# A cap moved from VectorE to GpSimd in a fused decoder layer, with a new instruction order in its loop

### Which function is being tuned?

```python
# stage 1, per channel
diff  = softplus(-f_pre) - softplus(-i_pre)          # f_pre, i_pre, h_pre = x @ W.T + b
log_f = -softplus(diff);  log_i = -softplus(-diff)
log_tilde_h = where(h_pre >= 0, log(relu(h_pre) + 0.5), -softplus(-h_pre))
h = exp(scan of log_f and log_i + log_tilde_h);  x = layernorm(x + h)
# stage 2: gated attention of x over ctx;  x = layernorm(x + head_norm(attention))
# stage 3: x = layernorm(x + x @ (W + lora).T + b)
```

### Which lines change?

The cap `a_cap` leaves VectorE's list and goes to GpSimd's, where it waits for the same semaphore, does the same operation and releases the same semaphore. GpSimd also counts a semaphore (`set_apart`) between the wait and the operation. In the setup the caps are put among GpSimd's subtractions `a_diff`; in `step` they stand at four places. The lists of TensorE, ScalarE and VectorE in `step` are reordered; the last step (`end`) is as before, and so is the setup apart from the caps.

```diff
 # VectorE
-            def a_cap(q, c):
-                dve.wait_ge(e_ready, q * CH + (c + 1))
-                V.tensor_scalar(soft[:, c % 2, 2, :], soft[:, c % 2, 2, :], CAP, None, ALU.min).then_inc(e_capped, 1)
 # GpSimd
+            def a_cap(q, c):
+                pool.wait_ge(e_ready, q * CH + (c + 1))
+                set_apart(pool, pool_passed)
+                G.tensor_scalar(soft[:, c % 2, 2, :], soft[:, c % 2, 2, :], CAP, None, ALU.min).then_inc(e_capped, 1)
...
 # GpSimd, step
+                if a:
+                    a_cap(q + 1, 1)
                 if f:
                     b_add(q - 1, 1)
                 if a:
                     a_diff(q + 1, 1)
                 b_mask(q, 0, 0)
+                if a:
+                    a_cap(q + 1, 2)
                 b_mask(q, 0, 1)
...
                 b_mask(q, 0, 3)
                 if a:
+                    a_cap(q + 1, 3)
                     a_diff(q + 1, 3)
...
                 b_mask(q, 1, 3)
                 b_add(q, 0)
                 if turn:
+                    a_cap(q + 2, 0)
                     a_diff(q + 2, 0)
 # TensorE, step (one of many places)
                     a_product(q + 1, 1, 0, 0, xb)
                     a_product(q + 1, 1, 0, 1, xb)
+                    a_product(q + 1, 1, 1, 0, xb)
                     a_product(q + 1, 1, 0, 2, xb)
                     a_product(q + 1, 1, 0, 3, xb)
                     a_product(q + 1, 1, 2, 0, xb)
                     a_product(q + 1, 1, 2, 1, xb)
-                    a_product(q + 1, 1, 1, 0, xb)
...
 # VectorE, step (one of many places)
+                b_head_norm(q, 0, steps_b)
                 b_weights(q, 1, 4, xb)
+                if f:
+                    f_shift3(q - 1)
                 b_weights(q, 1, 5, xb)
-                if f:
-                    f_shift3(q - 1)
-                b_head_norm(q, 0, steps_b)
```

More of the change, by code:

```diff
@@ L896, in step @@
                     a_product(q + 1, 1, 1, 2, xb)
+                    a_product(q + 1, 1, 1, 3, xb)
+                    a_product(q + 1, 2, 0, 0, xb)
+                    a_product(q + 1, 2, 0, 1, xb)
                 b_turn_x1(q, 0, xb)
-                if a:
-                    a_product(q + 1, 1, 1, 3, xb)
                 b_turn_x1(q, 1, xb)
                 if a:
-                    a_product(q + 1, 2, 0, 0, xb)
-                    a_product(q + 1, 2, 0, 1, xb)
                     a_product(q + 1, 2, 0, 2, xb)
@@ L912, in step @@
                     a_product(q + 1, 2, 1, 1, xb)
+                    a_product(q + 1, 2, 2, 0, xb)
                     a_product(q + 1, 2, 1, 2, xb)
-                    a_product(q + 1, 2, 1, 3, xb)
                 b_gates_x1(q, xb)
                 if a:
-                    a_product(q + 1, 3, 0, 0, xb)
+                    a_product(q + 1, 2, 1, 3, xb)
                 b_turn_gates(q)
                 if a:
-                    a_product(q + 1, 2, 2, 0, xb)
                     a_product(q + 1, 2, 2, 1, xb)
                     a_product(q + 1, 2, 2, 2, xb)
+                    a_product(q + 1, 2, 2, 3, xb)
                 b_cumulate(q)
                 if a:
+                    a_product(q + 1, 3, 0, 0, xb)
                     a_product(q + 1, 3, 0, 1, xb)
-                    a_product(q + 1, 3, 0, 2, xb)
                 b_rows(q)
                 if a:
-                    a_product(q + 1, 2, 2, 3, xb)
+                    a_product(q + 1, 3, 0, 2, xb)
+                    a_product(q + 1, 3, 1, 0, xb)
                 if f:
@@ L938, in step @@
                 if a:
-                    a_product(q + 1, 3, 1, 0, xb)
                     a_product(q + 1, 3, 1, 1, xb)
-                    a_product(q + 1, 3, 0, 3, xb)
+                    a_product(q + 1, 3, 1, 2, xb)
                 if f:
@@ L951, in step @@
                 if a:
-                    a_product(q + 1, 3, 1, 2, xb)
+                    a_product(q + 1, 3, 1, 3, xb)
                 b_spread_max(q, 0, 0)
                 if a:
-                    a_product(q + 1, 3, 1, 3, xb)
+                    a_product(q + 1, 3, 0, 3, xb)
                 b_scores(q, 0, 0, xb)
@@ L964, in step @@
                     f_last(q - 1, 1, 0, xb)
+                b_scores(q, 0, 1, xb)
+                b_spread_max(q, 0, 2)
+                if f:
                     f_last(q - 1, 1, 1, xb)
                     f_last(q - 1, 1, 2, xb)
-                b_spread_max(q, 0, 2)
-                b_scores(q, 0, 1, xb)
-                if f:
                     f_last(q - 1, 1, 3, xb)
@@ L974, in step @@
                 b_scores(q, 0, 2, xb)
+                b_spread_max(q, 0, 3)
+                if a:
+                    a_product(q + 1, 3, 2, 2, xb)
                 b_values(q, 0, 0, xb)
-                b_spread_max(q, 0, 3)
+                if a:
+                    a_product(q + 1, 3, 2, 3, xb)
                 if turn:
                     a_turn_x(q + 2, 0, xb)
+                b_values(q, 0, 1, xb)
+                if turn:
                     a_turn_x(q + 2, 1, xb)
-                b_values(q, 0, 1, xb)
                 b_values(q, 0, 2, xb)
                 b_values(q, 0, 3, xb)
+                if turn:
+                    a_product(q + 2, 0, 0, 0, xb)
                 b_scores(q, 0, 3, xb)
-                if a:
-                    a_product(q + 1, 3, 2, 2, xb)
-                    a_product(q + 1, 3, 2, 3, xb)
+                b_values(q, 0, 4, xb)
+                b_values(q, 0, 5, xb)
+                if turn:
+                    a_turn_x(q + 2, 2, xb)
                 b_spread_max(q, 1, 0)
                 if turn:
-                    a_turn_x(q + 2, 2, xb)
-                b_values(q, 0, 4, xb)
-                if turn:
                     a_turn_x(q + 2, 3, xb)
-                b_values(q, 0, 5, xb)
+                    a_product(q + 2, 0, 1, 0, xb)
                 b_values(q, 0, 6, xb)
-                if turn:
-                    a_product(q + 2, 0, 0, 0, xb)
                 b_values(q, 0, 7, xb)
@@ L999, in step @@
                     a_product(q + 2, 0, 0, 1, xb)
+                b_spread_max(q, 1, 1)
                 b_scores(q, 1, 0, xb)
-                b_spread_max(q, 1, 1)
                 if f:
@@ L1006, in step @@
                 b_spread_max(q, 1, 2)
+                b_scores(q, 1, 1, xb)
                 if f:
                     f_last(q - 1, 2, 3, xb)
-                    f_last(q - 1, 3, 0, xb)
-                b_scores(q, 1, 1, xb)
                 if turn:
                     a_product(q + 2, 0, 0, 2, xb)
+                b_spread_max(q, 1, 3)
                 if f:
+                    f_last(q - 1, 3, 0, xb)
                     f_last(q - 1, 3, 1, xb)
-                if turn:
-                    a_product(q + 2, 0, 2, 0, xb)
+                    f_last(q - 1, 3, 2, xb)
                 if a:
                     a_turn_hidden(q + 1, 0, xb)
-                b_spread_max(q, 1, 3)
                 if f:
-                    f_last(q - 1, 3, 2, xb)
                     f_last(q - 1, 3, 3, xb)
                 if turn:
-                    a_product(q + 2, 0, 1, 0, xb)
+                    a_product(q + 2, 0, 1, 1, xb)
+                    a_product(q + 2, 0, 0, 3, xb)
+                    a_product(q + 2, 0, 2, 0, xb)
+                    a_product(q + 2, 0, 1, 2, xb)
+                    a_product(q + 2, 0, 1, 3, xb)
+                b_values(q, 1, 0, xb)
                 b_scores(q, 1, 2, xb)
[L1026 to L1029, removed]
+                b_values(q, 1, 1, xb)
+                b_values(q, 1, 2, xb)
                 if a:
                     a_turn_hidden(q + 1, 1, xb)
[L1032 to L1035, removed]
+                b_values(q, 1, 3, xb)
                 if a:
@@ L1038, in step @@
                 if turn:
-                    a_product(q + 2, 0, 1, 3, xb)
                     a_product(q + 2, 0, 2, 1, xb)
-                b_values(q, 1, 3, xb)
+                    a_product(q + 2, 0, 2, 2, xb)
                 if a:
@@ L1044, in step @@
                 if turn:
-                    a_product(q + 2, 0, 2, 2, xb)
                     a_product(q + 2, 0, 2, 3, xb)
+                b_values(q, 1, 4, xb)
                 b_scores(q, 1, 3, xb)
-                b_values(q, 1, 4, xb)
                 b_values(q, 1, 5, xb)
@@ L1426, in step @@
                     b_head_rstd(q - 1, 1, steps_f)
-                b_split_hi(q, 0, xb, "x1T")
                 if a:
                     a_exp(q + 1, 1, 1)
+                    a_soft(q + 1, 1, 1)
+                b_split_hi(q, 0, xb, "x1T")
                 b_split_hi(q, 1, xb, "x1T")
                 if a:
-                    a_soft(q + 1, 1, 1)
                     a_soft(q + 1, 1, 2)
@@ L1435, in step @@
                 b_split_hi(q, 2, xb, "x1T")
+                b_split_hi(q, 3, xb, "x1T")
                 if a:
-                    a_soft(q + 1, 2, 0)
-                b_split_hi(q, 3, xb, "x1T")
+                    a_exp_diff(q + 1, 0)
```

(107 more changed lines are left out.)

### Where does the old version spend its time?

The page is one execution under the profiler, slowest core; times in us unless marked ns, Lnnn a source line. Parts: engine busy times, 40 slices in busy tenths (PEclk is TensorE's granted clock), DMA queues, the critical chain, the costliest instruction groups (busy, mean ns, idle before and its releaser), DMA issues. The chain is left out here.

```text
span 1267.0 us, 25939 instructions
## 1 busy us (share of the span) xinstructions
PE 1204.1 (95%) x8400; PEld 748.2 (59%) x8400; DVE 1044.8 (82%) x2865; ACT 1035.0 (82%) x2200; POOL 370.7 (29%) x434
## 2 busy tenths in 40 slices
PE   7998899999999999999999999999999999998685
PEld 4355556666665756666565656666565666655562
DVE  4665889889898988889898888979888897988665
ACT  5876698888979798998989899898989889796455
POOL 4122333233223323322332232232233233223140
PEclk9998999999999999999999999999999999999697
DMA  7210201212030121203012121202112120110101
GB/s 247 65 44 1 76 25 51 84 51 83 0 118 15 50 83 50 83 12 121 0 50 82 50 83 32 100 0 73 59 50 83 50 83 0 61 39 18 50 1 66
DMA packets 65505, 72.52 MB, mean 57 GB/s; under 512 B 5827, under 2 KB 38595, under 8 KB 65466
## 3 DMA queue, kind: packets, MB, share of 16 engines
q1 hardware_dynamic: 63882, 72.02, 17.3%
q10 hardware_dynamic: 1584, 0.01, 0.1%
HBM read 55.24 MB, written 16.78 MB: 57 GB/s over the span
## 5 line engine op out<-in xcount | busy, mean ns | idle before, releaser
L601 PE MATMUL bank<-xT_hi,w_hi 128*128 128x512 f16 x768 | 292.7, 381 | 4.8 <-DVE cand L1702 2.2
L602 PE MATMUL bank<-xT_lo,w_hi 128*128 128x512 f16 x768 | 291.9, 380 | 0.0
L603 PE MATMUL bank<-xT_hi,w_lo 128*128 128x512 f16 x768 | 291.8, 380 | 0.0
L2263 POOL TENSOR_SCALAR_AFFINE_SELECT dec<-dec 128x256 f32<-128x256 f32 x256 | 110.2, 454 | 515.6 <-ACT dec L1244 515.5
L1811 DVE SCALAR_TENSOR_TENSOR wts<-bank,dec 128x384 f32<-128x384 f32 x256 | 132.1, 548 | 48.1 <-PE bank L713 25.0
L1242 ACT ACTIVATE dec<-bank,a_tok 128x256 f32<-128x256 f32 x256 | 121.7, 475 | 52.3 <-PE bank L697 52.3
L2279 POOL TENSOR_TENSOR hn<-hn,normw_bc 128x1024 f32<-128x1024 f32 x31 | 73.5, 2371 | 238.2 <-DVE hn L1864 238.2
L603 PEld LDWEIGHTS bank<-xT_hi,w_lo 128*128 128x128 f16 x768 | 75.2, 98 | 91.4 <-issue 1.1
L1184 ACT ACTIVATE soft<-soft 128x512 f32<-128x512 f32 x192 | 118.9, 627 | 7.8 <-DVE soft L1684 3.7
L601 PEld LDWEIGHTS bank<-xT_hi,w_hi 128*128 128x128 f16 x768 | 80.6, 105 | 71.4 <-DVE splus L1705 7.6
L2252 POOL TENSOR_TENSOR fgate<-splus 128x512 f32<-128x512 f32 x64 | 81.7, 1276 | 105.3 <-DVE splus L1705 105.3
(11 more groups left out here) (188 smaller groups left out, 2857.7 us busy)
## 6 DMA issues: line engine op xcount, KB each, us to landing
x_in<-in_x_dram SPq DMA_DIRECT2D x16, 1024.0 KB, 6.6
x_res<-in_x_dram SPq DMA_DIRECT2D x16, 1024.0 KB, 7.3
ctx_v<-in_ctx_dram SPq DMA_DIRECT2D x64, 256.0 KB, 3.2
out_dram<-y SPq DMA_DIRECT2D x15, 1024.0 KB, 6.0
x<-in_L_attn_W_f_dram SPq DMA_DIRECT2D x1, 1024.0 KB, 5.9
y<-in_L_attn_W_i_dram SPq DMA_DIRECT2D x1, 1024.0 KB, 11.1
hid<-in_L_attn_W_h_dram SPq DMA_DIRECT2D x1, 1024.0 KB, 13.7
y<-in_L_ffn_W_dram SPq DMA_DIRECT2D x1, 1024.0 KB, 13.2
```

The lines of the kernel that those rows point to most:

```text
L601: pe.matmul(to[:, :], hi, xT_hi[:, part, :], start=(part == 0), stop=False)
L602: pe.matmul(to[:, :], hi, xT_lo[:, part, :], start=False, stop=False)
L603: mm = pe.matmul(to[:, :], lo, xT_hi[:, part, :], start=False, stop=(part == CH - 1))
L2263: last = G.affine_select(out=diag, in_=diag, compare_op=ALU.is_ge, fill=0.0, base=0, pattern=[[0, 2], [1, P]], channel_multiplier=-1)
```

### How fast was the old version?

| what | value |
|---|---|
| median of 3 runs | 1269.47 us (1268.85 to 1271.43) |
| profiled execution: its own time / span | 1269.25 us / 1267.0 us |
| TensorE (PE) busy | 1204.1 us, 95% |
| VectorE (DVE) busy | 1044.8 us, 82% |
| ScalarE (ACT) busy | 1035.0 us, 82% |
| GpSimd (POOL) busy | 370.7 us, 29% |
| TensorE's granted clock, mean | 0.979 of full |

### Did it help?

Change in run time: +8.0%.

The changed kernel takes 1371.64 us (1369.55 to 1373.9, 4 runs) against 1269.16 us for the kernel before, measured beside it: a ratio of 1.0804, with a 95% interval of 1.0779 to 1.0829. It is slower by about 102 us.

A forecast was written before the change was run, and what follows sets the result against it. TensorE was taken to bound the kernel where the change acts; steady loop -2 to +2 us plus first steps and last loop step -4 to +3 us gave about -1 us: 1268.2 us, range 1260 to 1277.

The forecast's parts named there:

- steady loop -2 to +2 us: Steady stretch of 922 us: TensorE idles only 5.2 us there, so the change shifts the time by -2 to +2 us.
- the way to be slower: Cap stuck behind masks or the addition: PSUM bank emptied late, TensorE waits 0.8 us in 14 steps, 11 us, ending at 1280.
- the gap that was named for it: On GpSimd, between the residual addition's end at 661.0 us and the subtraction at 664.3 us: 3.3 us that takes the cap.
- first steps and last loop step: TensorE's idle time at 64 to 140 us and partly at 1140 to 1200 us: a change of -4 to +3 us.

### Why was the prediction wrong: the loop's place in the code?

**What the loop is bound by.** The prediction said that TensorE bounds the loop, since it was busy for 916.76 us of 922 us, so that little could be won. That held: with the new order and without instruction fetches the loop did 5429 matmuls in 770 us, and before the change 5432.

**The step that failed** is the term "steady loop -2 to +2 us". It took a reordered loop to cost what its instructions and waits cost, and left out that the code itself has to be there. It measured 94.6 us instead, which eight do-nothing instructions ahead of the loop won back. The cause is that VectorE's instructions were fetched anew at every jump back of the loop. The change took 13 instructions out of VectorE's code ahead of the loop; the body, 265 instructions, then crossed one more border between blocks of 128 instructions (8 KB), and 5 blocks were fetched in each step. VectorE stood still for 1.64 and 4.41 us at a jump, 61.5 us in all, TensorE waited up to 5.8 us for the next split and ran at half its clock for some 6.8 us in most steps. Those eight, ahead of the loop in VectorE's code, brought the changed kernel from 1371.64 to 1277.01 us, two left it at 1381.39 us, and 115 put ahead of the unchanged loop made the kernel before take 1368.05 us instead of 1270.59 us.

**How the loss adds up.** In 770 us of the loop (300 to 1070 us) the changed kernel did 568 matmuls fewer than with the eight instructions; at 770/5429 = 0.142 us each that is 81 us. Its waits for the split were 53.5 us there, and a clock of 0.96 is at most 4% of 770, or 31 us: together 84 us. So up to somewhat over a third of the price is the clock that fell behind the gaps, and the rest the gaps themselves.

**The cap on GpSimd.** The prediction put it at 0.6 to 1.3 us, from a row of a subtraction of 1.28 us, and gave as the way to be slower a cap that gets stuck and costs TensorE 0.8 us in each step, 11 us in all. The cap took 1.484 us, above the range. It didn't get stuck in the new order: the cap of the next pair's first chunk ran in the gap that was named for it. In the old order it did, and worse than was thought: with the cap moved alone, to the same places in GpSimd's list, and VectorE's loop held at its old place in the code by 13 do-nothing instructions, the kernel took 1359.45 us without a fetch in the loop. So once the cap is on GpSimd the reordering, which the prediction took for small change, is worth about 82 us (1359.45 less 1277.01), and the danger was sized at 11 us where it is 89 us over the kernel before, the setup's caps included.

**The first steps.** The prediction gave "first steps and last loop step" -4 to +3 us. With the eight instructions, and so without the fetches in the loop, 6.4 us were left (1277.01 against 1270.59 us), and with the setup's five caps back on VectorE the kernel took 1270.11 us, as before the change. In the setup, for which the prediction had no term, ScalarE's logarithm waited 9.9 us for GpSimd's caps.

With the setup's caps left on VectorE and the loop past the block border, the change brings nothing: a ratio of 1.0003 (0.9989 to 1.0016). The busy times and waits that the prediction rested on could not show the danger. The packets of the instruction queue could, 18 in the whole run and none between 296 and 1082 us: the loop ran without fetches, a state that a change of the code's length can end.

### What carries over to other kernels?

When a change adds or removes instructions ahead of a loop or in it, count what each engine's code does to the loop's place, and compare the instruction queue's packets before and after first of all: here 5 more per step went with 94.6 us of the 102 us. An idle time put down to "issue" that comes at the same line once per jump back is the sign. A few do-nothing instructions ahead of the loop, put where the engine waits anyway, both test this and mend it; and an order can only be judged between kernels whose loops stay in place.

### What did the runs show of the hardware?

- VectorE's loop of 265 or 269 instructions ran without a fetch when it lay in three blocks of 128 instructions (8,192 bytes; 18 packets in the whole run), and fetched 5 blocks in every step when it lay in four (73 or 74 packets). This reads as its own blocks and one ahead, of which four stay and five don't. That is an inference: a body of this length lies in four blocks only if a border comes close behind its start, and no run tells the number of blocks from that border. The Trainium skill, page "Runtime: NRT & Kernel Launch", section "Instruction fetch mechanics", gives most engines 32 KiB of instructions, refilled in blocks of 16 KiB. Four blocks of 8 KB fit that size; the size of a block does not: packets of this queue were of 8,192 bytes, and borders 128 instructions apart, not 256.
- The long one of the two gaps at a jump (4.41 us, from 720.1 us on) fell in a stretch in which the data's DMA was 90 to 95% busy. In the rows below (windows view of the kernel after, DMA share and GB/s last) the first is one block fetched alone, and those from 717 to 725 us are that stretch. The packet in this gap started only at 722.5 us. Whether the load made that fetch later was not tried.

```profile
714.50:715.00 0.50, 0.50 (x7) 0.50 (x7) 0.50 (x2) 0.50 (x1) 0.00 (x0) 1.00 0.04 16
...
717.00:721.00 4.00, 3.88 (x22) 1.97 (x20) 1.49 (x3) 2.64 (x4) 0.00 (x0) 1.00 0.95 321
721.00:725.00 4.00, 1.59 (x9) 0.61 (x7) 0.47 (x5) 0.19 (x1) 0.00 (x0) 1.00 0.90 266
...
729.00:735.00 6.00, 6.00 (x21) 3.01 (x20) 3.91 (x6) 3.02 (x7) 1.48 (x1) 0.57 0.00 0
```

- The last of these rows is TensorE at work without a gap, at a granted clock of 0.57, right after its 5.8 us of idle time.
- On GpSimd the cap with one input took 1.484 us, longer than the subtraction with two inputs of the same size, 1.27 us. The Trainium skill, page "GPSIMD Engine Reference", section 4.1 "Engine selection", says that operations with one input run at roughly line rate there. This trace differs: the cap took 3.5 times VectorE's 0.419 us.
